# A second layer whose row sums and two of whose heads go by DMA, in a two-layer attention kernel

## The edit

In the second layer (the first is untouched):

- The inverted sums are turned by VectorE, stored to DRAM and spread by four DMAs; GpSimd multiplies the gated output by them. The spreading copy on VectorE and the four transposes on TensorE go.
- Heads 0 and 1 are no longer transposed by TensorE: VectorE turns them in blocks, two instructions a head, and two DMAs a head (store, load) place them. Of the other heads' transposed tiles VectorE copies one and ScalarE five (before: three and five).
- The 16 stacking DMAs of a row become one store of all parts (512 KB) to DRAM and eight loads of 128 KB; the first head's scores of a row wait for all eight.
- The residual is loaded a second time; the transposes of the next normalised row, both halves of the weighing and the output's projection move to other places in the row's order, the last one a row later.

```diff
-BY_DVE = {4: (), 8: (4, 5, 6)}
+BY_BLOCKS = 2
+BY_DVE = (4,)
...
             def load_row(r, par):
-                wait(sp, S1["res"], r - 1)
+                wait(sp, S1["nstep"], r - 1)
                 sp.dma_start(r_in[:, par], x1_l[r]).then_inc(e_loaded[par], 16)
+
+            def load_residual(r, par):
+                wait(sp, S1["fin"], r - 1)
+                sp.dma_start(r_res[:, par], x1_l[r]).then_inc(res_loaded[par], 16)
 
             def store_row(r, par):
                 wait(sp, S1["fin"], r + 1)
                 sp.dma_start(out_l[r], y_sb[:, par]).then_inc(e_stored[par], 16)
 
+            def store_sums1(r, par):
+                sp.wait_ge(S1["turned"], r + 1)
+                sp.sem_inc(sp_seen, 1)
+                wait(sp, r1_loaded, r * (16 * HH1))
+                sp.dma_start(sums_dram[par].rearrange("c (s j) -> s c j", j=SQ), rturned[:]).then_inc(r1_stored, 16)
+
+            def spread_sums1(r, par):
+                sp.wait_ge(r1_stored, r * 16 + 16)
+                sp.sem_inc(sp_seen, 1)
+                wait(sp, S1["og"], r)
+                for hh in range(HH1):
+                    sp.dma_start(rspread[hh * D1:(hh + 1) * D1],
+                                 sums_dram[par, 0:NH1 * JT].rearrange("(m g t) q -> g m (t q)", m=MT, g=HH1)[hh]
+                                 .partition_broadcast(D1)).then_inc(r1_loaded, 16)
+
+            def store_parts(r, par):
+                sp.wait_ge(S1["ke"], r + 1)
+                sp.sem_inc(sp_seen, 1)
+                sp.wait_ge(S1["qe"], r + 1)
+                sp.dma_start(parts_dram[par], qk_sb[:, par].rearrange("p a m w -> p a (m w)")
+                             ).then_inc(l1_stored[par], 16)
+
+            def load_stacked(par, nth):
+                sp.wait_ge(l1_stored[par], nth * 16)
+                src = parts_dram[par].rearrange("(g p) a x -> a p g x", g=HH1)
+                for n in range(HH1):
+                    for side, a in enumerate((n // 2, 2 + n % 2)):
+                        sp.dma_start(stacked1[n * D1:(n + 1) * D1, par, :, side].rearrange("p g m w -> p g (m w)"),
+                                     src[a]).then_inc(l1_stacked[par], 16)
+
+            def store_blocks1(r, h):
+                sp.wait_ge(S1["blk"], r * BY_BLOCKS + h + 1)
+                sp.sem_inc(sp_seen, 1)
+                wait(sp, b1_loaded[h], r * 16)
+                sp.dma_start(turned_dram[0, h].rearrange("s (j x) c -> (s j) (x c)", j=32),
+                             blocks[:, h].rearrange("p x t j -> p (x t j)")).then_inc(b1_stored[h], 16)
+
+            def load_turned1(r, h):
+                sp.wait_ge(b1_stored[h], r * 16 + 16)
+                sp.sem_inc(sp_seen, 1)
+                wait(sp, S1["av"], r * 2 - 1)
+                sp.dma_start(pT_sb[:, h].rearrange("p t (s c) -> p (t s) c", s=2),
+                             turned_dram[0, h].rearrange("s (p u) c -> p s (u c)", u=JT)).then_inc(b1_loaded[h], 16)
+
             def row1(b, k, prv, cur, nxt):
                 r = b * 2 + k
-                if not (isinstance(r, int) and r < 2):
-                    store_row(r - 2, k)
-                if cur and not (isinstance(r, int) and r + 2 >= NR1):
-                    load_row(r + 2, k)
+                par = (k + 1) % 2
+                if prv and not (isinstance(r, int) and r < 3):
+                    store_row(r - 3, par)
+                if prv:
+                    load_residual(r - 1, par)
+                if nxt and not (isinstance(r, int) and r + 3 >= NR1):
+                    load_row(r + 3, par)
+                if prv:
+                    store_sums1(r - 1, par)
                 if nxt:
-                    par = (k + 1) % 2
-                    sp.wait_ge(S1["ke"], r + 2)
-                    for hh in range(HH1):
-                        for n in range(HH1):
-                            q, k_ = n // 2, 2 + n % 2
-                            sp.dma_start(stacked1[n * D1:(n + 1) * D1, par, hh],
-                                         qk_sb[hh * D1:(hh + 1) * D1, par, q:k_ + 1:k_ - q]
-                                         ).then_inc(l1_stacked[par][hh], 16)
+                    store_parts(r + 1, par)
+                if cur:
+                    store_blocks1(r, 0)
+                if nxt:
+                    load_stacked(par, b + k + 1)
+                if cur:
+                    for h in range(1, BY_BLOCKS):
+                        store_blocks1(r, h)
+                    for h in range(BY_BLOCKS):
+                        load_turned1(r, h)
+                if prv:
+                    spread_sums1(r - 1, par)
 
             load_row(0, 0)
             load_row(1, 1)
-            each_row(sp, NR1, 2, row1)
+            each_row(sp, NR1, 2, row1, head=2, tail=2)
+            store_row(NR1 - 2, 0)
...
+            def normalise_outputs1(r):
+                pool.wait_ge(S1["gate"], r + 1)
+                pool.wait_ge(r1_loaded, (r + 1) * (16 * HH1))
+                wait(pool, S1["oe"], r)
+                nc.gpsimd.tensor_tensor(og_sb[:], gr_sb[:], rspread, ALU.mult).then_inc(S1["og"], 1)
...
             def scores1(r, h, par, nth):
                 g = r * NH1 + h
                 m, hh = h % MT, h // MT
-                if m == 0:
-                    pe.wait_ge(l1_stacked[par][hh], nth * (16 * HH1))
+                if h == 0:
+                    pe.wait_ge(l1_stacked[par], nth * (32 * HH1))
...
-            def turn_sums(S, r, bank):
-
-                pe.wait_ge(S["wide"], r + 1)
-                for m in range(MT):
-                    for t in range(JT):
-                        last = nc.tensor.transpose(bank[:, m, t * P:(t + 1) * P],
-                                                   rwide[:, t, m * P:(m + 1) * P], ident_sb[:])
-                last.then_inc(S["r"], 1)
 
...
                     if cur:
                         scores1(r, h, k % 2, b + 1)
-                    if cur and h >= 2:
+                    if h == NH1 - 1 and nxt and not (isinstance(r, int) and r + 2 >= NR1):
+                        turn_row(r + 2, k)
+                    if cur and h - 2 >= BY_BLOCKS:
                         turn_probs(S1, r, h - 2, NH1)
                     if prv and h < 2:
                         turn_probs(S1, r - 1, h + 6, NH1)
-                    if prv and h == 0:
-                        weigh_values(S1, r - 1, 0, NH1, D1, (k - 1) % 2)
-                    if nxt and h == 1:
+                    if nxt and h == 0:
                         pe.wait_ge(S1["xte"], r + 2)
                         wait(pe, S1["ve"], r + 1)
                         project(1, split1["q"]).then_inc(S1["q"], 1)
-                    if nxt and h == 2:
+                    if nxt and h == 1:
                         project(0, split1["k"]).then_inc(S1["k"], 1)
-                    if prv and h == 3:
-                        wait(pe, S1["fin"], r - 1)
-                        turn_sums(S1, r - 1, psJ[2])
-                        weigh_values(S1, r - 1, 1, NH1, D1, (k - 1) % 2)
+                    if prv and h in (2, 3):
+                        weigh_values(S1, r - 1, h - 2, NH1, D1, (k - 1) % 2)
...
-            def invert_sums(S, r, nh, par):
-                dve.wait_ge(S["exp"], (r + 1) * nh * 2)
-                v.reciprocal(rinv[:, 0:nh * JT], rsum[:, par, 0:nh * JT]).then_inc(S["den"], 1)
-                dve.wait_ge(S["den"], r + 1)
-                v.tensor_copy(rwide[:].rearrange("p t (h e) -> p t h e", h=nh),
-                              rinv[:, 0:nh * JT].rearrange("p (h t) -> p t h", t=JT).unsqueeze(3)
-                              .to_broadcast([P, JT, nh, MT * P // nh])).then_inc(S["wide"], 1)
-
-            def gates_over_sums(S, r, bank, par):
-
-                dve.wait_ge(S["r"], r + 1)
-                dve.wait_ge(S["ge"], r + 1)
+            def invert_sums1(r, par):
+                dve.wait_ge(S1["exp"], (r + 1) * NH1 * 2)
+                wait(dve, S1["turned"], r)
+                v.reciprocal(rpad[:, 0:NH1 * JT], rsum[:, par, 0:NH1 * JT]).then_inc(S1["den"], 1)
+                dve.wait_ge(S1["den"], r + 1)
+                wait(dve, r1_stored, r * 16)
+                v.transpose(rturned[:], rpad[:]).then_inc(S1["turned"], 1)
+
+            def turn_blocks1(r, h):
+
+                dve.wait_ge(S1["exp"], (r * NH1 + h) * 2 + 2)
+                wait(dve, b1_stored[h], r * 16)
+                for t in range(JT):
+                    last = v.transpose(blocks[:, h, :, t, :].rearrange("p (i u) j -> p i u j", u=JT),
+                                       p_sb[:, h, t, :].rearrange("p (u j i) -> p i u j", u=JT, j=32))
+                last.then_inc(S1["blk"], 1)
+
+            def gate_outputs1(r, par):
+                dve.wait_ge(S1["av"], r * 2 + 2)
+                dve.wait_ge(S1["ge"], r + 1)
+                wait(dve, S1["og"], r)
                 v.scalar_tensor_tensor(out=gr_sb[:].rearrange("p m j -> p (m j)"),
```

(200 more changed lines are left out.)

1 line of the change is left out of this document (removed).

## The program it belongs to

```python
x = x + layer0(_gn(x), ...)                       # 4 heads of 64
h = _gn(x)                                        # group norm, 32 groups
q, k, v = proj(Wq) * 32 ** -0.5, proj(Wk), proj(Wv)     # of h; 8 heads of 32
logits  = einsum('abhqc,abhkc->abhqk', q, k) + nonbatched_bias[:, None]
weights = softmax(logits, axis=-1)
wavg    = einsum('abhqk,abhkc->abhqc', weights, v)
wavg    = sigmoid(proj(Wg) + gating_bias) * wavg
x       = x + einsum('able,oe->ablo', wavg, Wo) + bo
```

## The kernel as it stood

| what | before |
|---|---|
| time, median of 3 (lowest to highest) | 4486.07 us (4476.7 to 4490.4) |
| profiled execution: time, span | 4465.07 us, 4462.9 us |
| second layer, 3000 to 4000 us: busy PE, DVE, ACT, POOL | 1000.00, 876.29, 848.13, 374.47 us |
| the same stretch: granted TensorE clock, DMA share, moved | 1.00, 0.41, 106 GB/s |
| first layer, 1000 to 2000 us: SyncE's wait for the blocks' store to land | 219.9 us in 168 waits |
| issue to landing, median: stacked (64 KB each) | 2.0 us |
| blocks to DRAM, blocks back (256 KB each) | 2.9, 3.0 us |
| spread of the sums from DRAM (128 KB each) | 3.0 us |

### Its profile

The page is one execution under the profiler, slowest core; times in us unless marked ns, Lnnn a source line. Parts: engine busy times, 40 slices in busy tenths (PEclk is TensorE's granted clock), DMA queues, the critical chain, the costliest instruction groups (busy, mean ns, idle before and its releaser), DMA issues.

```text
span 4462.9 us, 139591 instructions
## 1 busy us (share of the span) xinstructions
PE 4214.3 (94%) x39172; PEld 3135.2 (70%) x39172; DVE 3911.8 (88%) x12527; ACT 3565.6 (80%) x11400; POOL 2478.8 (56%) x2207
## 2 busy tenths in 40 slices
PE   4556999999999999999999799999999999999999
PEld 0014666667777666676767588888888888888887
DVE  7777999999999999999999688888888888888888
ACT  3445888888888888888888688888888888888887
POOL 3005888888888778888888533333333333333333
PEclk7778999999999999999999899999999999999999
DMA  8885666666666767666666444444444444444443
GB/s 329 324 317 168 224 222 220 221 223 221 224 221 224 219 220 225 221 223 221 222 222 224 138 105 106 106 106 106 106 106 106 106 106 106 106 106 106 106 106 92
DMA packets 780178, 787.33 MB, mean 176 GB/s; under 512 B 108272, under 2 KB 607344, under 8 KB 780144
## 3 DMA queue, kind: packets, MB, share of 16 engines
q1 hardware_dynamic: 780144, 786.93, 57.5%
HBM read 443.75 MB, written 208.67 MB: 146 GB/s over the span
## 4 chain that ended last, share of the span: by engine, by line
PE 48%; DVE 21%; issue 13%; ACT 10%; DMA 4%; SPq 2%; DVEq 1%; ACTq 1%; POOL 1%; POOLq 0%
PE ps L773 11%; PE ps L675 10%; ACT p_sb L872 7%; DVE prod L1081 7%; DVE ps L1063 6%; PE ps L691 6%; PE ps L635 6%; PE ps L821 4%; DVE qk_sb L1123 4%; PE ps L809 4%; DVE nmax L1063 2%; PE ps L665 2%; DMA p_sb<-in_ln_b_dram 2%; PE ps L593 1%; DMA abuf<-in_ln_b_dram 1%
## 5 line engine op out<-in xcount | busy, mean ns | idle before, releaser
L1063 DVE CUSTOM_DVE_ANT_0 ps<-ps,nbias 128x256 f32<-128x256 f32 x4096 | 1643.2, 449 | 279.8 <-PE ps L635 217.9
L872 ACT ACTIVATE p_sb<-ps,nmax 128x256 f32<-128x256 f32 x2048 | 950.4, 483 | 318.8 <-DVE nmax L1063 318.8
L861 ACT ACTIVATE p_sb<-ps,nmax 128x256 f32<-128x256 f32 x2048 | 960.7, 481 | 245.3 <-DVE nmax L1063 237.4
L1081 DVE STREAM_TRANSPOSE prod<-p_sb 128x256 f32<-128x256 f32 x1024 | 604.7, 632 | 58.7 <-ACT p_sb L872 52.8
L675 PE MATMUL ps<-ident_sb,p_sb 128*128 128x128 f32 x4096 | 615.0, 273 | 0.0
L1063 DVE DVE_READ_ACCUMULATOR2_ANT nmax<- 128x1 f32 x4096 | 587.6, 143 | 0.0
L490 POOL TENSOR_TENSOR og_sb<-gr_sb,prod 128x512 f32<-128x512 f32 x256 | 325.6, 1272 | 362.6 <-DMA prod<-sums_dram 259.9
L1123 DVE SCALAR_TENSOR_TENSOR qk_sb<-ps,qk_sb 128x512 f16<-128x512 f32 x768 | 508.4, 693 | 15.3 <-ACT qk_sb L904 9.9
L540 POOL TENSOR_TENSOR ya<-ya,mean_r 128x512 f32<-128x512 f32 x128 | 164.4, 1285 | 631.5 <-DMA ya<-x_dram 625.7
L665 PE MATMUL ps<-pT_sb,v_sb 128*64 128x256 f32 x4096 | 498.5, 384 | 4.4 <-issue 1.2
L675 PEld LDWEIGHTS ps<-ident_sb,p_sb 128*128 128x128 f32 x4096 | 479.6, 141 | 12.3 <-ACT p_sb L861 0.4
(11 more groups left out here) (144 smaller groups left out, 9577.9 us busy)
## 6 DMA issues: line engine op xcount, KB each, us to landing
turned_dram<-prod SPq DMA_DIRECT2D x512, 256.0 KB, 2.9
pT_sb<-turned_dram SPq DMA_DIRECT2D x512, 256.0 KB, 3.0
stacked<-qk_sb SPq DMA_DIRECT2D x2048, 64.0 KB, 2.0
prod<-sums_dram SPq DMA_DIRECT2D x512, 128.0 KB, 3.0
x_in<-in_x_dram SPq DMA_DIRECT2D x128, 256.0 KB, 3.0
w_in<-in_ln_w_dram SPq DMA_DIRECT2D x128, 256.0 KB, 3.0
b_in<-in_ln_b_dram SPq DMA_DIRECT2D x128, 256.0 KB, 3.1
x_dram<-x SPq DMA_DIRECT2D x128, 256.0 KB, 2.2
```

The source lines that it names most:

```text
L861: nc.scalar.activation(p_sb[:, h % 4, t, :], psS[h % 2][:, t, :], ACT.Exp, bias=nmax[:, par, 2 * h + t:2 * h + t + 1], scale=-1.0, accum_o ...
L872: nc.scalar.activation(p_sb[:, h, t, :], psS0[h][:, t, :], ACT.Exp, bias=nmax[:, par, 2 * h + t:2 * h + t + 1], scale=-1.0, accum_out=rsum ...
L1063: last = v.tensor_tensor_reduce(bank[:, t, :], bank[:, t, :], nbias[:, h, t, :], 1.0, BIG, ALU.add, ALU.min, nmax[:, par, 2 * h + t:2 * h ...
L1081: last = v.transpose(blocks[:, h, :, t, :].rearrange("p (i u) j -> p i u j", u=JT), p_sb[:, h, t, :].rearrange("p (u j i) -> p i u j", u=J ...
```

## Forecast, written ahead of the run

The prediction took SyncE's in-order queue as the limit: 11.7 us of issues plus two DRAM waits make 15.7 us a row against 14.87, some 100 us more, less a little for estimated issue times: 4570 us, range 4400 to 4680.

## On the chip

The kernel now needs 3.8% more time.

The changed kernel takes 4650.13 us (median of four runs, 4637.4 to 4666.92), the kernel before, beside it, 4481.39 us. The ratio is 1.0377 (95% interval 1.0338 to 1.0416): slower by 169 us.

A forecast was written before the change was run, and what follows sets the result against it.

The forecast's parts named there:

- TensorE is the limit, and 1.31 us a row of transposes go off it, worth 168 us: Second layer: without two heads' and the sums' transposes, TensorE alone would allow 13.6 us a row, 168 us less over 128 rows.
- SyncE's in-order issues and waits become the limit, at 15.7 us a row: Second layer: SyncE replaces TensorE as limit; 11.7 us of issues plus two DRAM waits make 15.7 us against 14.87.
- The row's first scores wait for all eight loads, so TensorE must follow: Second layer: a row's first scores wait for all eight stacking loads, so TensorE follows SyncE's 15.7 us a row.
- SyncE's sum: SyncE's row: 11.7 us of issues plus two waits, each about 2.9 us less 0.9 us of other issues: 15.7 us.
- If the loads are issued like whole tiles, SyncE needs 13.3 us and the time is 4375 us: Strongest opposing case: DRAM loads issue in 0.44 us, three compute engines bind near 14 us; faster had chance 0.28.
- that sum's 106: SyncE's 15.7 us against 14.87: 0.8 us a row, some 100 us slower, lowered a little because issue times were estimates.

## Looking back

### Why the time rose, and what of the prediction held

The main cause: the change makes q and k of the next row pass through DRAM between a row's first scores and the next row's first scores, and the next row's scores wait for all eight loads. In the mean of 61 rows that loop is 16.06 us: 6.01 us to the split parts, 2.99 us until their store lands, 3.22 us to issue the eight loads, 3.59 us until the last one lands, 0.25 us of short steps. A row took 14.87 us before, when TensorE was never idle and the DMAs that the first scores need had landed some 3 us early. Shown four ways: in all 61 rows every step of the loop starts within 0.15 us of the end of the step before; this part alone, put into the kernel before, cost 364 us (4854.92 us, a loop of 17.47 us); with the loop cut by loading the parts of the row before, and every transfer kept, the changed kernel fell from 4650 to 4529.71 us; with 1.9 us a row of other issues taken off SyncE and the loop kept, it fell only to 4625.3 us. What the way over DRAM costs apart from the wait for all eight loads was not tried.

Point by point:

- *TensorE is the limit, and 1.31 us a row of transposes go off it, worth 168 us.* The removal is real, and so was the limit, but it is not worth 168 us. With the loop cut and the four DMAs that spread the sums left out, the kernel took 4422.52 us against 4478.08 us for the kernel before on that chip: 56 us, 0.44 us a row. TensorE still idled 0.50 us a row there, most of it in a wait for ScalarE ahead of the transposes that the change has moved, and was busy for 13.95 us a row and not 13.57. Why its busy time did not shrink by all of 1.31 us stays open.
- *SyncE's in-order issues and waits become the limit, at 15.7 us a row.* This is the step that failed. Direction and place were right, the name of the limit was not: the loop over DRAM set every row, at 16.06 us, and SyncE was ready for the parts each time. SyncE's order is the second limit: with the loop cut it alone set the row at about 15 us (4529.71 us). That its sum came within 0.4 us of the row is in part luck, as its errors cancel. The issues were put at 11.7 us and took about 9.2: eight stacking loads 3.65 us and not 5.1 (0.43 us each, where a DMA of the old stacking took 0.60), four spreads 1.85 us and not 2.5. About 2.2 us a row between the issues was put at nothing: it is neither an issue nor a wait that the profile lists. All waits together were 4.7 us and not 4.0. Between the parts' store and the loads SyncE waited 0.64 us for the store and 1.29 us for VectorE's blocks of head 0, together nearly the 2.0 us that were put there; the wait for head 1's blocks was 2.45 us, 2.0 expected, and 3.3 us with the loads early.
- *The row's first scores wait for all eight loads, so TensorE must follow.* Named, but only as a consequence of SyncE's sum. A sum from scores to scores was missing. With the landings of the kernel before (2.9 and 3.0 us), its 0.64 us an issue and the 6 us that the changed kernel needs to the parts, it would have been 16.4 us, above SyncE's 15.7.
- *If the loads are issued like whole tiles, SyncE needs 13.3 us and the time is 4375 us.* The condition came true (0.43 us each), and the time rose all the same: the sum of 13.3 us lacked the time between the issues, and the loop over DRAM was not in it at all.
- *4570 us, between 4400 and 4680.* Measured 4650: 169 us slower where 84 were forecast. A row of 16.1 us is 0.4 us above the sum for SyncE, some 50 us over 128 rows, and the some 20 us taken off that sum's 106 for the form of the issues went the wrong way.

What the parts cost, by runs that are single but for two, and so good to some 10 or 15 us: the computing engines give 56 us; SyncE's order with the spreads in it costs 107 us (4529.71 less 4422.52), the loop 120 us more (4650 less 4530); alone the loop costs 203 us (4625.3 less 4422.52). Each taken against the kernel before on its own chip, they are 94, 130 and 190 us. The two overlap, so removing either one pays only until the other binds.

The Trainium skill, "DMA: Bandwidth & Descriptors", section "Two DMAs through the same engine are not ordered", says that a DMA that reads what another writes must not be issued before the first one's semaphore has come. The kernel does that, and the trace shows its price: 2.86 us between the store's issue and the first load's in the row shown, 3.0 us in the mean. The same page of the Trainium skill, section "Anatomy of one DMA" (of the path that GpSimd issues on), gives about 2.0 us plus bytes over 436 GB/s; for 512 KB that is 3.2 us as an estimate. This kernel issues on SyncE; the changed kernel's mean of 2.99 us is near the estimate, and the median of 4.5 us with the eight loads issued ahead of the store is not.

### What to carry to other kernels

When data goes over DRAM between two stages of a pipeline over rows, sum the loop from a row's first use to the next row's first use (compute, store until landed, issue, load until landed) before anything else: deep buffers do not shorten it if the next row's input is made only after this row has started. Then sum the issuing engine's own order as a second loop, with the issue time of each form of DMA; take both before counting what the computing engines save. What an engine saves is worth at most the gap to the next loop: with both loops out of the way it was still only 0.44 us of 1.31 here, and with them in place the row grew.

### What the runs showed of the hardware

- The time to issue a DMA on SyncE did not go by its bytes: 0.34 us for 256 KB of blocks to DRAM and 0.35 us for the 512 KB of parts, 0.43 us for 128 KB loaded from DRAM to 32 partitions, 0.60 us for 64 KB from SBUF to SBUF, 0.57 us for the 16 KB of sums. Between the groups of issues of a row lay another 2.2 us in all that were neither an issue nor a wait that the profile lists.
- Landing times changed with the transfers around them. Without the four spreads the parts' store landed in 2.65 us in the mean and not 2.99. The block stores of a row landed in a median of 3.2 us in the changed kernel and in 4.5 us when all eight stacking loads and the parts' store went ahead of them (DMA share 0.79 and 0.85):

```profile
parts_dram<-qk_sb SPq DMA_DIRECT2D x66, 512.0 KB, 4.5
turned_dram<-prod SPq DMA_DIRECT2D x132, 256.0 KB, 4.5
```

With the loads ahead SyncE's wait for those stores rose from 2.45 us a row (151.8 us over 62 rows) to 3.3 us (217.5 us over 66 rows).
